# Softmax attention: each score product written as four products of 32 keys

### What does this kernel compute?

```python
qkv = x @ qkv_w.T + qkv_b
qkv = qkv.reshape(B, L, 3, H, D).transpose(2, 0, 3, 1, 4)
q, k, v = (qkv[0], qkv[1], qkv[2])
q = apply_rotary(q, cos, sin)
k = apply_rotary(k, cos, sin)
attn = jnp.einsum('bhqd,bhkd->bhqk', q, k) * scale
attn = jax.nn.softmax(attn, axis=-1)
out = jnp.einsum('bhqk,bhkd->bhqd', attn, v)
...
x = x + 0.5 * _L0_ffn_ref(_layernorm(x, axis=-1), ...)
x = x + _L0_attn_ref(_layernorm(x, axis=-1), ...)
x = x + 0.5 * _L0_ffn_ref(_layernorm(x, axis=-1), ...)
x = x + 0.5 * _L1_ffn_ref(_layernorm(x, axis=-1), ...)
x = x + _L1_attn_ref(_layernorm(x, axis=-1), ...)
x = x + 0.5 * _L1_ffn_ref(_layernorm(x, axis=-1), ...)
```

### What does the change do?

Each score product of 128 keys is written as four products of 32 keys. A product's weights are then 50 rows by 32 columns, its output 32 partitions of the same PSUM bank; the queries that stream are the same 512, once for each of the four. Scores thus go in tiles of 64 rows by 32 columns, eight to a pair of heads, in place of tiles of 64 rows by 128 columns, two to a pair. The signal to ScalarE stays on the last product of the pair.

```diff
             pair = 2 * group + e
             for s in range(2):
                 rows = slice(s * STACK, s * STACK + QK_ROWS + MAX_ROWS)
-                instruction = T.matmul(k.ps[:, SCORE_BANKS[i % 3][s], :], d.stack[b % 2][rows, 1, pair, kt * P:(kt + 1) * P],
-                                       d.stack[b % 2][rows, 0, pair, half * BANK:(half + 1) * BANK], start=True, stop=True)
+                for j in range(HPG):
+                    keys = kt * P + 32 * j
+                    instruction = T.matmul(k.ps[32 * j:32 * (j + 1), SCORE_BANKS[i % 3][s], :],
+                                           d.stack[b % 2][rows, 1, pair, keys:keys + 32],
+                                           d.stack[b % 2][rows, 0, pair, half * BANK:(half + 1) * BANK], start=True, stop=True)
             instruction.then_inc(k.a_score, 1)
```

### Where does the old version spend its time?

The page is one execution under the profiler, slowest core; times in us unless marked ns, Lnnn a source line. Parts: engine busy times, 40 slices in busy tenths (PEclk is TensorE's granted clock), DMA queues, the critical chain, the costliest instruction groups (busy, mean ns, idle before and its releaser), DMA issues.

```text
span 1199.5 us, 22563 instructions
## 1 busy us (share of the span) xinstructions
PE 1006.0 (84%) x8494; PEld 470.1 (39%) x8526; DVE 602.7 (50%) x1798; ACT 787.4 (66%) x1178; POOL 434.8 (36%) x425
## 2 busy tenths in 40 slices
PE   4679899899999999999979989887978776989920
PEld 3432222223223332222246656544545444656620
DVE  5555748643654325212145436678877744524522
ACT  1557878889999999999934746655555422556510
POOL 4121212221102312544111545445643582555345
PEclk9888989999999999999999989899999887999975
DMA  5260731620148400300011333200000011333422
GB/s 161 75 97 19 116 41 37 106 33 1 31 58 162 112 2 7 130 28 25 25 31 54 115 93 103 61 22 16 21 13 2 24 43 46 114 107 107 128 64 68
DMA packets 85346, 74.86 MB, mean 62 GB/s; under 512 B 11960, under 2 KB 79416, under 8 KB 84344
## 3 DMA queue, kind: packets, MB, share of 16 engines
q1 hardware_dynamic: 75444, 55.61, 20.6%
q0 software_dynamic: 8192, 16.79, 4.8%
q10 hardware_dynamic: 1604, 0.99, 0.3%
HBM read 39.28 MB, written 33.95 MB: 61 GB/s over the span
## 4 chain that ended last, share of the span: by engine, by line
PE 52%; ACT 18%; DVE 17%; issue 4%; POOL 4%; DMA 3%; SPq 0%; POOLq 0%; ACTq 0%; DVEq 0%
ACT attn_probs L1368 16%; PE ps L1820 11%; PE ps L1073 9%; PE ps L1846 5%; PE ps L816 5%; PE ps L1056 5%; PE ps L636 3%; PE ps L1832 3%; POOL moe_back L1765 2%; PE ps L2128 2%; DVE lin_scores L2256 2%; PE ps L1810 2%; PE ps L2052 1%; PE ps L2142 1%; DMA stack<-qk_parts 1%
## 5 line engine op out<-in xcount | busy, mean ns | idle before, releaser
L1368 ACT ACTIVATE attn_probs<-ps 128x1024 f32<-128x1024 f32 x512 | 481.3, 1081 | 58.3 <-PE ps L1056 57.9
L1073 PE MATMUL ps<-attn_probs,attn_v 128*18 128x512 f32 x2048 | 272.4, 604 | 6.0 <-DVE room L1319 5.4
L1056 PE MATMUL ps<-stack 50*128 50x512 bf16 x1024 | 167.7, 387 | 13.2 <-DMA stack<-qk_parts 3.5
L1754 POOL DMA_INDIRECT slots<-moe_xr,moe_slot x128 | 125.2, 978 | 140.6 <-issue 67.2
L1765 POOL DMA_INDIRECT moe_back<-results,moe_slot x128 | 123.7, 967 | 102.2 <-PE ps L1810 42.4
L1820 PE MATMUL ps<-stack,lin_scores 128*128 x312 | 153.5, 615 | 0.0
L1056 PEld LDWEIGHTS ps<-stack 50*128 50x128 bf16 x1024 | 36.0, 94 | 252.9 <-ACT attn_probs L1368 235.4
L1926 ACT ACTIVATE lin_scores<-ps 128x256 f32<-128x256 f32 x156 | 58.4, 382 | 96.8 <-PE ps L1820 96.8
L1899 DVE TENSOR_TENSOR lin_scores<-ps,lin_scores 128x256 f32<-128x256 f32 x156 | 59.1, 419 | 111.9 <-ACT lin_scores L1926 111.8
L1846 PE MATMUL ps<-stack,lin_scores 128*128 x624 | 83.5, 276 | 4.8 <-ACT lin_heads_out L1939 4.8
L1846 PEld LDWEIGHTS ps<-stack,lin_scores 128*128 128x128 f32 x624 | 75.9, 192 | 6.5 <-issue 6.5
(11 more groups left out here) (235 smaller groups left out, 1450.7 us busy)
## 6 DMA issues: line engine op xcount, KB each, us to landing
moe_gathered<-slots SPq DMA_DIRECT2D x76, 128.0 KB, 2.3
results<-lin_heads_out SPq DMA_DIRECT2D x76, 128.0 KB, 1.8
stack<-qk_parts SPq DMA_DIRECT2D x36, 256.0 KB, 8.7
qk_parts<-moe_xr SPq DMA_DIRECT2D x32, 128.0 KB, 2.4
qk_parts<-moe_xr SPq DMA_DIRECT2D x16, 192.0 KB, 11.2
stack<-in_expert_w SPq DMA_DIRECT2D x1, 3072.0 KB, 11.5
slots<-zeros SPq DMA_DIRECT2D x1, 3008.0 KB, 12.9
slots<-zeros SPq DMA_DIRECT2D x1, 2496.0 KB, 21.8
```

Of the source, the lines that this page charges most:

```text
L1056: instruction = T.matmul(k.ps[:, SCORE_BANKS[i % 3][s], :], d.stack[b % 2][rows, 1, pair, kt * P:(kt + 1) * P], d.stack[b % 2][rows, 0, pa ...
L1073: instruction = T.matmul(k.ps[32 * j:32 * j + STRIP, PV_BANK, :], d.v[:, b % 2, kt, first:first + STRIP], d.probs[:, n % A_PROBS, j * BANK ...
L1368: A.activation(d.probs[:, n % A_PROBS, 2 * e * BANK:2 * (e + 1) * BANK], k.ps[:, banks[0]:banks[1] + 1, :].rearrange("p a n -> p (a n)"), ...
L1754: G.indirect_dma_start(out=k.dram["slots"][half][0:SLOT_TILES[r] * P], out_offset=bass.IndirectOffsetOnAxis(ap=d.slot[:, FIRST[r] + at, c: ...
```

### How fast was the old version?

| | before |
|---|---|
| median of 3 runs | 1198.48 us (1196.40 to 1204.92) |
| the profiled execution's own time | 1201.29 us |
| its span | 1199.5 us |
| TensorE matmuls busy | 1006.0 us, x8494 |
| TensorE weight loads busy | 470.1 us, x8526 |
| ScalarE busy | 787.4 us |
| first score product, last exponential | 69.2 us, 601.9 us |

### Faster or slower?

Run time went up by 0.54%.

The change makes the kernel slightly slower: 1208.40 us (median of 12 runs, 1203.15 to 1214.60) against 1200.64 us (12 runs, 1195.92 to 1208.83). The ratio is 1.0054, with a 95% interval of 1.0033 to 1.0075; the two medians by themselves are 7.8 us apart.

What follows compares the result with a forecast made beforehand. ScalarE was taken to bound attention, TensorE close behind. At most half of 51 us of changeover gaps, 25 us of TensorE, was to go, and about a quarter, 6 us, to reach the end: about 1193 us, range 1176 to 1220.

Steps and rivals of the forecast that it cites:

- the changeover: Between weighted sums and scores in attention: two gaps of about 0.1 us a step, 51 us of TensorE, at most half saved.
- its three classes: Whole kernel: chances 0.30 faster by over 1%, 0.47 within 1%, 0.23 slower by over 1%.
- the price of the added instructions: Score products in attention: the added records cost at most some tens of ns a step to start.
- ScalarE bounds attention: Attention: a step of two exponentials takes at least 1.88 us on ScalarE, with TensorE close behind.
- The eight narrow tiles of a pair run side by side: Score products: eight new tiles overlap on disjoint pieces of the array and the same two banks, with the same streaming time.
- The strongest way to slower: Score products: narrow upper and lower row tiles don't overlap, 0.43 us a step, 110 us of TensorE, about half hidden: 1250 us.

### Why was the prediction wrong?

The prediction was 1193 us, 0.5% faster, from a saving at the changeovers between score products and weighted sums; the kernel became 0.54% slower (1208.40 against 1200.64 us, ratio 1.0033 to 1.0075). The time lies within the range it gave and in the likeliest of its three classes (within 1%, chance 0.47), but that is luck: the saving wasn't there, and the loss wasn't in the sum.

- **The main cause.** The loss comes from the number of TensorE instructions, 6144 more; it doesn't need the narrow tiles. With the old tiles of 64 by 128, and each score product cut instead into four products of 128 queries, TensorE has the same number of instructions, and the kernel took 1208.76 us, 1.0062 of before (1.0038 to 1.0087).
- **How it reaches the end.** In attention, TensorE stands still in the middle of a group of products, waiting for no signal, around the loads of queries and keys for the next sequence (over 12 us about one stop they kept the DMA engines 84% busy). A second trace of the change shows three such stops with 2.94, 1.51 and 1.32 us idle, 5.8 us of the 8.9 by which attention grew; the old tiles with split queries show three of 2.75, 1.13 and 1.58 us. In the first trace of the change they come to 0.21, 1.07 and 1.87 us of 8.0; about 3 us more go with half the clock for 6.8 us, behind a wait for VectorE that the kernel before has too.
- **Why TensorE stands still.** TensorE's instruction packets went from 73 to 97, and TensorE went on 2.2 to 3.8 us after one of them had begun. The packets do come late: those ahead of the stops near 369 and 385 us began some 220 and 100 TensorE instructions later than in a kernel with the same instructions and an eighth of the loads, which has no such stop. And they hold the instructions that TensorE stops at: in five traces of four programs the nine stops of sequence 3 come after 9069, 9581, 8044, 7020 and 7532 TensorE instructions, each 108 or 109 above a multiple of 256, the number of instructions in a packet. The Trainium skill (Runtime: NRT & Kernel Launch, Instruction fetch mechanics) says that a sequencer fetches its instructions by its own DMA queue in blocks of 16 KiB, 256 instructions, and that crossing a block is mostly hidden. The 24 added packets of 16 KB for 6144 instructions agree with the size; the stops of over 1 us show that it isn't always hidden beside heavy loads.
- **What cutting the loads showed.** With seven eighths of the loads for sequences 3 and 4 left out, the change has no stop in sequences 2 to 4 of the batch in either of two traces, and these three sequences are 3.2 and 2.1 us longer than with the old tiles and the same light loads, in place of 8.7 and 8.5 with full loads. But the medians of 24 runs stayed 5.1 us apart (1205.5 and 1200.4 us). In the two pairs of traces 3.3 and 2.6 us of it lie behind attention, where TensorE's clock was at half for 122.6 and 119.0 us against 108.6 and 108.5; full-load traces with the same added instructions have none of it (597.4 and 597.9 us behind attention, at half clock for 112.2 and 114.8 us; before 597.6 and 112.2) or 5 us of it (602.6, 125.2). The clock isn't the whole loss of the change: in 10 runs of it and 23 of the kernel before, taken together, the mean granted clock is the same (0.9374 and 0.9373) and the medians are 6.3 us apart. So the average share of the stops in the 0.54%, and why the light kernel keeps a lower clock behind attention, stay open.
- **The step that failed first: the changeover.** Two gaps of about 0.1 us a step were put down to the change of column width between 128 and 32, and at most half of that time was to go. None went. With both kinds of product 32 columns wide, the gaps are still 0.11 us, and scores follow scores after 1.54 us in place of 1.52 in a step without other products. The Trainium skill (TensorEngine Tiling (Array Packing), Key Properties) says that a change of tiling mode, not only of tile, drains TensorE. The row height still changes from 64 to 128, and the gaps that stayed agree with it.
- **The step that failed second: the price of the added instructions.** It was put at some tens of ns a step at most, and then left out of the sum, though 256 steps at 20 ns would be 5 us, close to the 6 us of saving hoped for. Starting them costs less: sixteen products take 0.62 us where four took 0.60, and sequence 4, where no trace has a stop, takes 121.48 us in place of 121.04, 0.44 us in 64 steps or 7 ns a step, 1.8 us in all. The supply of the instructions, the larger part in the second trace, wasn't in the sum at all.
- **What held.** ScalarE bounds attention; its wait for scores is 57.9 us before and 64.2 after. The eight narrow tiles of a pair run side by side. The strongest way to slower that was named, upper and lower row tiles that no longer overlap, would have added 0.43 us to a step; the step grew by 0.02 us.

### What carries over to other kernels?

Price a change that multiplies instructions twice: by what each costs to start, and by the stretches in which the engine's instruction packets share the DMA engines with large loads. A busy engine whose next instruction waits for "issue" in the middle of a group, between a weight load and its own product for instance, shows the second cost. To part the shape of a tile from the number of instructions, cut the same product along its other side, so that the count rises and the tile stays. To see whether a refill is late, compare at which instruction the same packet begins with heavy and with light loads.

### What did the runs show of the hardware?

A stop need not fall where instructions are densest. With narrow tiles only in the last 40 of 64 steps of each sequence the longest stops were 5.00 us, among narrow products, and 3.13 us, among the weighted sums of a step with wide ones; with narrow tiles only in the first 24 the kernel took 1215.40 us, more than with narrow tiles throughout, though it has fewer instructions. In all fifteen stops of the five traces with added instructions and full loads, TensorE went on 1.2 to 2.0 us after a packet of its instruction queue had ended, and the nine of sequence 3 stand a multiple of 256 instructions apart, to within one. A fall of the clock can follow a stop: behind one of 3.64 us TensorE was granted half of its clock, 1.2 of 2.4 GHz, for 3.4 us, and a group of scores took 1.05 us in place of 0.62.
